# Four graph layers: look-ups in float32, weights loaded at the start, unchecked loads, and a wait before each group of scatters

### Which function is being tuned?

```python
x = _layernorm(x + _L0_gnn_ref(x, edge_index, edge_attr_128, ...))   # 8 heads, softmax over dst
x = _layernorm(x + _L1_gnn_ref(x, edge_index_t, ...))                # below
x = _layernorm(x + _L2_gnn_ref(x, edge_index, edge_attr_128, ...))   # sums edge_attr by src, MLP
x = _layernorm(x + _L3_gnn_ref(x, ..., edge_index))                  # top 8 by src, softmax

def _L1_gnn_ref(node_states, edges, kernel, kernel_attention):
    dst, src = edges[:, 0], edges[:, 1]
    h = jnp.matmul(node_states, kernel)
    scores = leaky_relu(score_dst[dst] + score_src[src], 0.2)
    scores = jnp.exp(jnp.clip(scores, -2.0, 2.0))
    scores_sum = segment_sum(scores, dst, n_nodes)
    ...
```

### What does the change do?

Four parts. In `stage_move` the look-ups use one float32 matmul for each tile in place of three in bfloat16, so the splitting work of ScalarE and VectorE goes; and GpSimd waits before each group of scatters until the four of the group in front have landed. The weights of all three tables are loaded on ScalarE's queue in the first stage and combined in one `stage_weights`. The first `stage_steps` works from the first key of every group (a new input), and the counting in the first node table goes. In `stage_gate` three loads of a step's value lose their run-time check.

```diff
 # stage_move, gpsimd
                     pool.wait_ge(s_ready, g + 1)
+                    if g:
+                        pool.wait_ge(s_sc[(g - 1) % S], 16 * G * ((g - 1) // S + 1))
                     for j in range(G):
                         nc.gpsimd.indirect_dma_start(
 # stage_move, tensor: lookups
-                    pe.wait_ge(s_low, g + 2)
+                    pe.wait_ge(s_run, g + 2)
...
-                        for n in range(3):
-                            before = part[:, u, n, j - 1, :, :] if j else part[:, (u - 1) % R, n, G - 1, :, :]
-                            nc.tensor.matmul(to, ohtb[:, u, j * P:(j + 1) * P], before, start=(n == 0), stop=False)
+                        before = cnt[:, u, j - 1, :, :] if j else cnt[:, (u - 1) % R, G - 1, :, :]
+                        nc.tensor.matmul(to, oht[:, u, j * P:(j + 1) * P], before, start=True, stop=False)
 # stage_move, scalar: a second copy of the turned one-hots, in float32; high and middle go
                     nc.scalar.activation(ohtb[:, u, :], pst[:, :], ACT.Copy).then_inc(s_ohtb, 1)
+                    nc.scalar.activation(oht[:, u, :], pst[:, :], ACT.Copy).then_inc(s_oht, 1)
-                pipeline(act, GE, (spread, 1, KE), (turned, 2), (high, 2), (earlier, 2), (middle, 3), (index, 5), (put, 5, KE), ring=R)
+                pipeline(act, GE, (spread, 1, KE), (turned, 2), (earlier, 2), (index, 5), (put, 5, KE), ring=R)
 # stage_move, vector: below_high and below_middle go
-                pipeline(dve, GE, (hot, 3, KE), (fill, 6, KE), (below_middle, 3), (choose, 4), (onehots, 0), (running, 1),
-                         (below_high, 2), (position, 4), ring=R)
+                pipeline(dve, GE, (hot, 3, KE), (fill, 6, KE), (choose, 4), (onehots, 0), (running, 1), (position, 4), ring=R)
 # stage_constants
+        @block.scalar
+        def _(act):
+            act.dma_start(v.first_keys[0:NBX, :], v.dst_first.broadcast_to([NBX, GE])).then_inc(v.s_first, 16)
+            act.wait_ge(s_set, 3)
+            weight_loads(act, v)
 # stage_node_table, vector
-                def below(b, u, use):
-                    if later(b, 1):
-                        dve.wait_ge(s_cnt, b)
-                    nc.vector.tensor_scalar(junk[:, :], v.dstk, v.blk[:, ds(b, 1)], None, ALU.is_lt, ALU.add,
-                                            accum_out=count[:, ds(b, 1)]).then_inc(s_cnt, 1)
-                side = [(below, 0)] if count is not None else []
-                pipeline(dve, NBX, (stage, 0), *side, (put, 2), ring=R)
+                pipeline(dve, NBX, (stage, 0), (put, 2), ring=R)
 # stage_gate, look and hot; spread alike
-                    b = pe.value_load(steps[0:1, 1, ds(k, 1)], min_val=0, max_val=NBX - 1)
+                    b = step_value(nc, pe, steps, 1, k, NBX - 1)
 # build
-        stage_weights(nc, v, "w1", v.W1, v.W1t, [(v.a1[C:2 * C, :], 0, C, 0), (v.a1[0:C, :], 0, C, X8)], v.rhs)
...
-        stage_weights(nc, v, "w3", v.W3, v.W3t,
```

More of the change, by code:

```diff
@@ L74, in _ @@
         def _(sp):
-            sp.wait_ge(s_set, 7)
+            sp.wait_ge(s_set, 10)
             half = (TR * P - E) // 2
@@ L90, in _ @@
             sp.dma_start(v.dsti[0:ETAIL, TE - 1:TE], v.dst[(TE - 1) * P:E, None]).then_inc(v.s_in, 16)
+        @block.scalar
[3 more added lines that the diff above has]
+            weight_loads(act, v)
         @block.vector
         def _(dve):
+            for w in v.tables:
+                nc.vector.memset(w.ab[:, :], 0.0).then_inc(s_set, 1)
             nc.vector.memset(v.X[:, NB - 1:NBX, :], 0.0).then_inc(s_set, 1)
@@ L117, in _, with weight_loads, stage_weights @@
             nc.vector.tensor_copy(v.dstk[:, :], v.dsti[:, :]).then_inc(s_cp, 1)
[L120 to L127, removed]
-        with nc.Block() as block:
+def weight_loads(act, v):
+    for w in v.tables:
+        act.dma_start(w.wt[:, :], w.wt_dram).then_inc(v.s_w, 16)
+        act.dma_start(w.rhs[:, 0:C], w.w_dram).then_inc(v.s_w, 16)
+        for row, first, n, col in w.vectors:
+            act.dma_start(w.ab[first:first + n, col:col + 1], row).then_inc(v.s_w, 16)
+def stage_weights(nc, v):
+    s_p, s_e = v.sem("w_p"), v.sem("w_e")
+    with nc.psum_tensor("w_ps", [P, 512], F32) as ps:
+        with nc.Block() as block:
+            @block.tensor
+            def _(pe):
+                pe.wait_ge(v.s_w, 16 * sum(2 + len(w.vectors) for w in v.tables))
+                for n, w in enumerate(v.tables):
+                    last = nc.tensor.matmul(ps[:, n * 2 * X8:(n + 1) * 2 * X8], w.wt[:, :], w.ab[:, :], start=True, stop=True)
+                last.then_inc(s_p, 1)
             @block.vector
             def _(dve):
-                nc.vector.memset(ab[:, :], 0.0).then_inc(s_z, 1)
                 dve.wait_ge(s_p, 1)
[L133 to L146, removed]
+                for n, w in enumerate(v.tables):
+                    nc.vector.tensor_copy(w.rhs[:, C:C + 2 * X8], ps[:, n * 2 * X8:(n + 1) * 2 * X8]).then_inc(s_e, 1)
 RING = 2
@@ L193, in flat, with stage_node_table @@
     return ap.rearrange("p a c -> p (a c)")
-def stage_node_table(nc, v, name, rhs, table, scores, count=None, loads=(), kept=W):
+def stage_node_table(nc, v, name, rhs, table, scores, loads=(), kept=W):
     R = 4
@@ L208, in stage_node_table @@
         psh = [mem.enter_context(nc.psum_tensor(f"{name}_psh{u}", [P, 512], F32)) for u in range(R)]
-        if count is not None:
-            s_cnt = v.sem(name + "_cnt")
-            junk = mem.enter_context(nc.sbuf_tensor(name + "_junk", [P, TR], F32))
         out = table.rearrange("(b p) w -> p b w", p=P)
@@ L292, in stage_steps @@
         first_i, first, fgroup = sb("_fi", [P, 1], I32), sb("_f", [P, 1]), sb("_fg", [P, 1])
+        if count is None:
+            keys, smaller = sb("_key", [P, groups]), sb("_less", [P, groups])
         started, row = sb("_st", [P, 2, 512]), sb("_row", [1, 4, 512])
@@ L299, in _ @@
             def _(pe):
-                nc.tensor.matmul(ps[0:NBX, 0:1], count[:, 0:NBX], v.ones[:, 0:1], start=True,
-                                 stop=True).then_inc(s_pe, 1)
-                pe.wait_ge(s_dve, 5 + full)
+                if count is None:
+                    pe.sem_inc(s_pe, 1)
+                else:
+                    nc.tensor.matmul(ps[0:NBX, 0:1], count[:, 0:NBX], v.ones[:, 0:1], start=True,
+                                     stop=True).then_inc(s_pe, 1)
+                pe.wait_ge(s_dve, (7 if count is None else 5) + full)
                 for n in range(1 + full):
@@ L310, in _ @@
                 dve.wait_ge(s_pe, 1)
[L312 to L315, removed]
+                if count is None:
+                    dve.wait_ge(v.s_first, 16)
+                    link(nc.vector.tensor_copy(keys[0:NBX, :], v.first_keys[0:NBX, :]))
+                    link(nc.vector.tensor_scalar(fgroup[0:NBX, :], v.part[0:NBX, :], float(P), None, ALU.mult))
+                    link(nc.vector.tensor_scalar(smaller[0:NBX, :], keys[0:NBX, :], fgroup[0:NBX, 0:1], None, ALU.is_lt,
+                                                 ALU.add, accum_out=first[0:NBX, 0:1]))
+                    link(nc.vector.tensor_scalar(first[0:NBX, :], first[0:NBX, :], -1.0, 0.0, ALU.add, ALU.max))
+                else:
+                    size = float(G * P)
+                    link(nc.vector.tensor_scalar(first_i[0:NBX, :], ps[0:NBX, 0:1], 1.0 / size,
+                                                 -0.5 + 0.25 / size, ALU.mult, ALU.add))
+                    link(nc.vector.tensor_copy(first[0:NBX, :], first_i[0:NBX, :]))
                 link(nc.vector.tensor_scalar(fgroup[0:NBX, :], first[0:NBX, :], float(groups - 1), None, ALU.min))
@@ L500, in spread @@
                 def spread(k, u, use):
-                    g, _ = step_of(nc, act, steps, k, GE)
+                    g = step_value(nc, act, steps, 0, k, GE - 1)
                     if later(k, R):
@@ L564, in hot @@
                 def hot(k, u, use):
-                    b = dve.value_load(steps[0:1, 1, ds(k, 1)], min_val=0, max_val=NBX - 1)
+                    b = step_value(nc, dve, steps, 1, k, NBX - 1)
                     if later(k, R):
@@ L1090, in stage_move @@
     s_oh, s_cnt, s_run, s_ohtb = (sem("r_" + n) for n in ("oh", "cnt", "run", "ohtb"))
-    s_first = sem("r_first")
-    s_high, s_rest, s_middle, s_low = (sem("r_" + n) for n in ("high", "rest", "middle", "low"))
+    s_oht = sem("r_oht")
     s_q, s_qm, s_look, s_mul, s_pos, s_place = (sem("r_" + n) for n in ("q", "qm", "look", "mul", "pos", "place"))
@@ L1107, in stage_move @@
         ohtb, qm = sb("_ohtb", [P, R, G * P], BF16), sb("_qm", [P, R, G, P], BF16)
-        cnt, mul = sb("_cnt", [P, R, G, NBX]), sb("_mul", [P, 2, G, 2, NBX])
-        part, rest = sb("_part", [P, R, 3, G, 2, NBX], BF16), sb("_rest", [P, 2, G, NBX])
+        oht = sb("_oht", [P, R, G * P])
+        cnt, mul = sb("_cnt", [P, R, G, 2, NBX]), sb("_mul", [P, 2, G, 2, NBX])
```

(71 more changed lines are left out.)

### Where does the old version spend its time?

How to read it: one execution, slowest core, us unless ns; L and a number is a source line. 1 busy time by engine, 2 the same in 40 slices (tenths; PEclk the granted TensorE clock), 3 DMA queues, 4 the chain that set the end, 5 groups by cost and what they waited for, 6 DMA issues and landing times. The chain is left out here.

```text
span 9689.9 us, 202597 instructions
## 1 busy us (share of the span) xinstructions
PE 6561.2 (68%) x43540; PEld 5423.0 (56%) x43541; DVE 6708.6 (69%) x13147; ACT 1597.7 (16%) x4982; POOL 6455.3 (67%) x7772
## 2 busy tenths in 40 slices
PE   4999999997388266766666359996578810077443
PEld 3888888886277255555555237773368710066333
DVE  6444444444677698888887248887478899999336
ACT  1111111110211144444443001110100000011000
POOL 2777777772188367777777748882067788877772
PEclk9999999999699699999998579997589955599556
DMA  3777777774177166666666699992079932399554
GB/s 94 208 207 207 208 208 206 207 208 139 53 207 206 52 190 205 206 207 207 206 207 208 188 145 272 270 270 66 10 203 263 263 93 73 78 262 255 160 161 116
DMA packets 2114486, 1742.89 MB, mean 180 GB/s; under 512 B 377267, under 2 KB 1838644, under 8 KB 2114212
## 3 DMA queue, kind: packets, MB, share of 16 engines
q1 hardware_dynamic: 1220182, 819.70, 29.0%
q10 hardware_dynamic: 708032, 472.39, 19.3%
q0 software_dynamic: 186160, 449.72, 16.6%
HBM read 1289.54 MB, written 453.29 MB: 180 GB/s over the span
## 5 line engine op out<-in xcount | busy, mean ns | idle before, releaser
L1617 POOL DMA_INDIRECT z_xg<-table,srci x1664 | 1885.7, 1133 | 507.1 <-issue 482.1
L1152 POOL DMA_INDIRECT sorted<-m_rows,srci x1612 | 1626.0, 1009 | 538.9 <-issue 435.7
L452 POOL DMA_INDIRECT g_xg<-table,srci x1612 | 1582.4, 982 | 491.2 <-issue 470.7
L1484 PE MATMUL n_ps<-n_row,n_oh 128*128 128x257 f32 x3712 | 879.4, 389 | 219.6 <-DVE n_row L1460 200.9
L471 PE MATMUL g_psg<-g_wg,g_eT 128*128 128x136 f32 x3224 | 1027.5, 474 | 0.0
L1677 PE MATMUL z_ps<-z_wrow,z_oh 128*128 128x132 f32 x3712 | 655.4, 332 | 482.4 <-DVE z_wrow L1841 250.1
L1484 PEld LDWEIGHTS n_ps<-n_row,n_oh 128*128 128x128 f32 x3712 | 679.2, 190 | 419.8 <-issue 336.1
L488 PE MATMUL g_psx<-scores,g_hot 128*128 x3608 | 840.0, 362 | 70.8 <-DVE e_score L579 63.5
L1677 PEld LDWEIGHTS z_ps<-z_wrow,z_oh 128*128 128x128 f32 x3712 | 565.3, 231 | 572.6 <-issue 540.9
L471 PEld LDWEIGHTS g_psg<-g_wg,g_eT 128*128 128x128 f32 x3224 | 769.3, 324 | 191.0 <-issue 191.0
L488 PEld LDWEIGHTS g_psx<-scores,g_hot 128*128 128x128 f32 x3608 | 806.9, 329 | 94.1 <-issue 90.2
(11 more groups left out here) (412 smaller groups left out, 13078.1 us busy)
## 6 DMA issues: line engine op xcount, KB each, us to landing
n_row<-sorted SPq DMA_DIRECT2D x464, 520.0 KB, 4.6
z_buf<-gathered ACTq DMA_DIRECT2D x464, 256.0 KB
g_keys<-dst_row ACTq DMA_DIRECT2D x451, 256.0 KB
ag_buf<-gated SPq DMA_DIRECT2D x451, 256.0 KB, 3.2
m_keys<-dst_row ACTq DMA_DIRECT2D x451, 256.0 KB
gathered<-z_xg SPq DMA_DIRECT2D x416, 256.0 KB
gated<-g_y SPq DMA_DIRECT2D x403, 256.0 KB, 2.5
g_eT<-in_attr_t SPq DMA_DIRECT2D x402, 256.0 KB
```

Of the source, the lines that this page charges most:

```text
L452: nc.gpsimd.indirect_dma_start(out=xg[:, u, j, :], out_offset=None, in_=v.table[:, :], in_offset=bass.IndirectOffsetOnAxis(ap=v.srci[:, t: ...
L1152: nc.gpsimd.indirect_dma_start(out=v.sorted[:, :], out_offset=bass.IndirectOffsetOnAxis(ap=place[:, t:t + 1], axis=0), in_=rows[:, u, j, : ...
L1484: last = nc.tensor.matmul(ps[u % 4][:, 0:ROW], oh[:, u, j, :], row[:, u, j, 0:ROW], start=(j == 0), stop=(j == G - 1))
L1617: nc.gpsimd.indirect_dma_start(out=xg[:, u, j, :], out_offset=None, in_=v.table[:, :], in_offset=bass.IndirectOffsetOnAxis(ap=v.dsti[:, t: ...
```

### How fast was the old version?

| | |
|---|---|
| time, median of 3 runs | 9697.82 us (9697.33 to 9701.98) |
| the profiled execution, time and span | 9691.67 us, 9689.9 us |
| its mean granted TensorE clock | 0.858 |
| busy share: PE, PEld, DVE, ACT, POOL | 68%, 56%, 69%, 16%, 67% |
| scatters of the second pass (L1152), POOL | 1612 instructions, 1626.0 us busy, mean 1009 ns, idle before them 538.9 us |
| DMA over the span | 1742.89 MB, mean 180 GB/s |

### What was expected?

The prediction took GpSimd's issue of scatters to bound the second pass. It added 1045 us of waits and took off 75 us of savings, 9698 + 1045 - 75 = 10668 us, and predicted 10660 us, range 10300 to 11020 us.

### What happened to the run time?

The kernel now needs 7.6% more time.

The changed kernel takes 10428.64 us (median of 8 runs, 10423.49 to 10433.51), against 9694.68 us for the kernel before timed beside it (8 runs, 9685.5 to 9701.98). The ratio is 1.0757, with a 95% interval of 1.0745 to 1.0769: 734 us slower. The profiled execution has a span of 10432.6 us, against 9689.9 us.

What follows compares the result with a forecast made beforehand.

Steps and rivals of the forecast that it cites:

- GpSimd's issue of scatters bounds the second pass: Second pass: 1612 scatters take 1626.00 of 2118 us, with gaps POOL is occupied about 2110 us; VectorE and TensorE have slack.
- the wait lays bare one landing for each group: Second pass: POOL stands still from a group's last issue until that scatter lands, 402 waits of 1.6 to 3.4 us.
- The size of that term: Second pass: growth from the 402 new waits, between 640 and 1370 us, taken as 1045 us.
- The 2.6 us: Second pass: time taken for each wait, an estimate between slot refills 3.4 and 1.6 us after a group's last issue.
- What is given back: Outside the second pass: savings of 75 us, from the first node table and three weight stages.
- the first node table: First node table: takes 120 us; the last, without counting, took 82 us at half the clock, so some 45 us go.
- three weight stages: Weight stages: the last took about 6.5 us; three of them give 20 to 30 us.
- The other savings: First pass: its unchecked loads stand on engines taken to wait for GpSimd, so nothing was counted for them.
- The strongest rival: Second pass: landing is over once a group is issued, only savings remain, about 9625 us; chance 0.04 for faster by over 0.2%.

### Why was the prediction right, and where its terms were off?

The forecast was 10660 us and the kernel took 10428.64 us. The main cause of the slower time is the new wait, by which GpSimd (POOL) stands still before each group of four scatters until the group in front has landed. Put into the kernel before by itself it made it 811 us slower (9690.43 to 10501.24 us); taken out of the changed kernel it made it 813 us faster (10428.64 to 9615.27 us). The other parts of the change save 75 us together (9690.43 to 9615.27 us), and 811 - 75 = 736 us agrees with the measured loss of 734 us.

**That GpSimd's issue of scatters bounds the second pass: right.** Before, its 1612 scatters were busy for 1626.0 us of a pass of 2116.0 us, with a gap of 0.30 us behind nearly each. Without the wait, and with the float32 look-ups in place, the pass was 2093.9 us; the waits that were added to POOL's sequence, and those alone, made the pass longer.

**That the wait lays bare one landing for each group: right.** The forecast said that POOL would stand still from the end of a group's last issue until that scatter had landed. It did, for 2.37 us on average, 394 times. With the wait set one group further back, 5.06 us of issue lie over the landing, and the time was 9623.17 us, as good as without any wait. With a second wait in each group the time rose by another 824 us.

**The size of that term: too high.** The prediction took 402 waits of 2.6 us, 1045 us; the pass grew by 799.8 us. Two things were missed. First, a wait does not come on top of the 0.30 us gap that stands before each scatter, it takes its place, which takes off 402 × 0.305 = 123 us. Second, a wait took 2.38 us on average over all 402 (934.9 us put down to the landing and 22.8 us put down to ScalarE) and not 2.6 us, which takes off another 88 us. That leaves 835 us. The rest is in the issue. The scatter instructions had taken 1009 ns on average and took 971 ns, 60 us less over 1612 of them. The gaps inside the groups took 25 us more (1208 gaps took 392.9 us, where 0.305 us each would have made 368 us): 18 of them, one in every 22 groups and always behind a group's first scatter, are 1.68 us long, as here in the last group:

```profile
6278.92 0.96 POOL L1164 DMA_INDIRECT sorted<-m_rows,srci  x1 [2.27 <-DMA sorted<-m_rows,srci]
6281.56 0.96 POOL L1164 DMA_INDIRECT sorted<-m_rows,srci  x1 [1.68 <-issue]
```

The kernel with the wait alone has 18 such gaps too, and neither the kernel before nor the changed kernel without the wait has one; what causes them is open. 835 - 60 + 25 = 800 us is the whole growth.

The 2.6 us came from slot refills, one 3.4 us and one 1.6 us after a group's last issue, and the value between them was a guess. Over the whole pass of the kernel before, at 206 GB/s, the refill went out 3.2 us (median) after the group's last issue had ended, and in the changed kernel, at 149 GB/s, 1.7 us. By the semaphore updates in the traces a group's last scatter had landed 3.0 us (median) after the end of its issue before, and 1.5 us after it in the changed kernel; POOL's next scatter started 0.8 us later still. So the landing got shorter once the wait was there, as the forecast had supposed, by more than it had supposed, and POOL's own start after the landing came on top.

A page bears on the size. The Trainium skill, "DMA: Bandwidth & Descriptors", section "Anatomy of one DMA — SWDGE (gpsimd) path", gives the time of one DMA from GpSimd as about 2.0 us and its bytes over 436e3; for a tile of 128 rows of 1040 bytes that is 133,120 bytes and an estimate of 2.3 us. The trace agrees for one such scatter, counted from the start of its issue: 49 others of the same size, ahead of the pass in the changed kernel, landed after 2.4 us.

```profile
L1037 POOL DMA_INDIRECT sorted<-t_loops,loop_at x49: 957/961/1171, 3264.0 to 3325.1; - x49
...
DMA to landing us min/median/max: 2.4/2.4/3.2
```

The idle 2.26 us in most waits are another stretch: they begin only when the issue of 0.96 us has ended, and they run on to POOL's next scatter. All these scatters have one size, so no run here shows how the time divides into a constant and a part for the bytes.

**What is given back: the sum right by luck, the split not.** The forecast was 75 us, 45 for the first node table and 20 to 30 for three weight stages, and the kernel without the wait was 75 us faster than the kernel before. The first node table went from about 107 to 85 us:

```profile
core 0: us, PE busy (x) PEld busy (x) DVE busy (x) ACT busy (x) POOL busy (x), PEclk, DMA share, GB/s
44.00:151.00 107.00, 48.69 (x150) 31.27 (x150) 105.76 (x200) 25.05 (x101) 0.00 (x0) 1.00 0.11 33
...
38.00:123.00 85.00, 48.54 (x150) 31.38 (x150) 18.71 (x100) 25.01 (x101) 0.00 (x0) 1.00 0.14 41
```

That is 22 us and not 45, for two reasons. The window that was read for it, 44 to 164 us, held 13 us of the next stage besides. And its VectorE time fell from 105.76 to 18.71 us while its length stopped at 85 us at full clock, about that of the last node table (82 us at half the clock): so the clock does not set the length, and the further saving that was expected from it did not come. The weight stage at the start gave about 6 us (the table's first work starts at 38.2 in place of 44.0 us), and the stretch with the one in the middle is 5 us shorter. Behind the second pass nothing was gained: it took 7 us longer, though its weight stage is gone. So the terms that were counted gave some 33 us where they can be read.

The other savings had been counted as nothing. The tail of the first pass, between the starts of its last gather and of its last sum, fell from 113.0 to 103.2 us. There no gather sets the pace and the unchecked loads are the only change; it was 103.3 us without the wait, and 114.5 us in the kernel before with the wait alone, whose loads are checked. No run took them alone, so the cause is argued and not shown. From there to the first scatter of the second pass it took 1043.5 us in place of 1066.8, 23 us less: 5 of it stand in the stretch with the middle weight stage, 6 stand in the shorter start of the second pass, and 12 in the stage in between (the 451 products of POOL, 556.5 in place of 568.9 us from first to last), whose code is the same and whose gain is open. The second pass gave 22 us without the wait, all of it in the issue: its 1612 scatters were busy for 1603.9 us in place of 1626.0.

**The strongest rival, that the refill's delay was SyncE's and the landing long over: wrong.** POOL waits for the scatters' own semaphores, with no instruction of SyncE between, and it saw the landing even later than the refill did, 2.26 against 1.71 us after the last issue. With that wait taken out its gap at the same place was 0.30 us.

### What carries over to other kernels?

A queue that is bound by its issue should not wait for its own newest transfer: the cost here was the number of waits times what is left of the wait when the gap that stood there is taken off, 402 × 2.0 us. If an order between transfers is needed, try a wait for one that lies further back than the landing time: set to the group two in front, with 5.06 us of issue between, it was free here (9623.17 us, against 9615.27 us with no wait). The landing can be read from what the kernel before releases on it (a slot's refill), but only roughly. It holds the traffic of that stretch (3.2 us at 206 GB/s became 1.7 us at 149 GB/s), and it leaves out how long the waiting engine takes to start again; one refill at the end of the pass, 1.6 us, even lay under the 2.38 us that a wait took.

### What did the runs show of the hardware?

**A wait for one's own scatter took the same behind two and behind four.** It was 2.39 us with two scatters (266 KB) since the wait before, 2.37 us with four (532 KB). This does not test the size of a transfer: scatters are issued 1.27 us apart and land 1.5 us after their issue has ended, so at most the last two are under way either way.

**The landing was slower in an unpaced stream.** From the end of a group's last issue to its landing it was 3.0 us (median) in the kernel before, 3.1 us in the changed kernel without the wait, at 206 and 207 GB/s, and 1.5 us in both kernels that wait for every group, at 149 GB/s.

**Issue is slower in a busier pass.** The same scatter instruction has a median of 959 to 961 ns in every kernel. Its mean was 1009 ns in the kernel before and 995 ns without the wait, at 206 and 207 GB/s; 971 and 973 ns in the two kernels with one wait for each group, at 149 GB/s; and 965 ns with two, at 116 GB/s. VectorE's share of the pass falls along with the traffic, so which of the two lengthens the issue is not shown.

**With the wait TensorE's granted clock was lower.** In the second pass of the changed kernel it is 0.76; without the wait it is 0.91, here the window of the kernel without the wait, as above for the changed one:

```profile
3367.00:5485.00 2118.00, 1555.75 (x13659) 1332.98 (x13656) 1476.30 (x2909) 811.98 (x2059) 1603.96 (x1613) 0.91 0.67 207
```

The clock of a stretch is a mean over its two levels, 1.2 and 2.4 GHz. TensorE's busy time went from 1555.75 to 1887.79 us with it. With the wait put alone into the kernel before, the granted clock of the pass fell likewise, from 0.90 to 0.72, and with two waits for each group it was 0.69. TensorE stood still more before these falls: in the changed kernel its first matmul of a group waited 715.8 us in all for ScalarE, in the kernel before 408.9 us. That the pauses are the reason is a reading, not shown by a run of its own. The lower clock cost nothing that can be seen, as the growth of the pass is accounted for without it, and TensorE had some 1000 us of slack there.
